# A two-layer cross attention kernel on 8 cores: engine orders and PSUM banks rearranged, transposes of x 0 ahead of the first product with query weights

## The diff under test

The orders of TensorE, VectorE, ScalarE and GpSimd are written anew, and the bank of nearly every product. On TensorE, the transposes of x 0 move from behind the keys of source 1 to in front of the product of keys 0 with the query weights, and the transposes of x 1 in front of the second such product. Some operations change engine: C 0 (the centering matrix scaled by the second norm's weights), the copy of W1, the copies of transposed probabilities 0 and 1, of transposed x 3, of layer 1 contexts 1 to 3, the norming of fside 2 and one key bias go to VectorE; the norming of ctx 3, the copies of t 2, yvT 3, chi 0, x1T 1 and layer 1's transposed probabilities 3 go to ScalarE; the norming of probabilities 0 goes from VectorE to GpSimd, and layer 1's transposed probabilities 1 from ScalarE to VectorE. Semaphores follow. Loads and their order stay. Products and transposes are the same ones. The order of the two groups "keys 0, transposed bias rows" on TensorE is the same in both kernels.

```diff
-B1_BANK, M_BANK, W1_BANK, C1_BANK, WR_BANK, MEAN_BANK, BIAS_BANK = 1, 0, 4, 3, 6, 0, 2
-K_BANK = (0, 3)
-A_BANK = (2, 6)
...
+B1_BANK, M_BANK, W1_BANK, C1_BANK, WR_BANK, MEAN_BANK, BIAS_BANK = 0, 1, 2, 3, 5, 0, 4
+K_BANK = (1, 4)
+A_BANK = (3, 7)
...
+R1_SCALAR = ((1, 1), (2, 0), (3, 0))
+R1_VECTOR = ((0, 0), (0, 1), (1, 0), (2, 1), (3, 1))
...
-            root_x(3)
             root_yv(2)
             shift_yv(2)
+            root_x(3)
             root_yv(3)
             shift_yv(3)
+            scale_fc()
+            norm_probs(0)
+            sum_bo()
             norm_probs(1)
-            sum_bo()
             mul_mean()
-            scale_fc()
-            low_W(0)
             mul_bf()
             norm_probs(2)
+            low_W(0)
             mul_b0()
...
             warm_exp()
-            make_C(0)
             make_C(1)
             copy_keys(0)
+            copy_xT(0)
             copy_A(0)
             copy_keys(1)
             scale_A(0)
-            copy_xT(0)
             copy_xT(1)
             copy_A(1)
+            copy_M()
             scale_A(1)
-            copy_M()
+            norm_ctx(0)
             norm_fside(0)
-            norm_ctx(0)
             copy_t(0)
+            copy_values(0)
             copy_yvT(0)
-            copy_values(0)
             copy_xT(2)
             norm_ctx(1)
             norm_fside(1)
             copy_t(1)
+            copy_values(1)
             copy_yvT(1)
-            copy_values(1)
+            copy_t(2)
             exps(0)
-            copy_xT(3)
+            copy_yvT(2)
             exps(1)
-            norm_fside(2)
             norm_fside(3)
-            copy_yvT(2)
-            copy_probT(0)
+            norm_ctx(3)
+            exps(2)
+            copy_yvT(3)
+            average_F()
+            high_ctx(0)
             high_W(0)
-            copy_probT(1)
-            average_F()
-            exps(2)
             high_ctx(1)
+            copy_probT(2)
             exps(3)
-            copy_probT(2)
+            high_ctx(2)
             acc_b0()
             acc_bf()
+            high_F()
+            high_o(0)
+            copy_biases()
             copy_probT(3)
-            high_o(0)
-            high_ctx(2)
             high_o(1)
-            high_F()
             high_ctx(3)
-            copy_biases()
             high_o(2)
-            key_bias(1, 0)
             copy_x1T(0)
-            copy_W1()
             key_bias(1, 1)
             high_o(3)
             key_bias(2, 0)
             copy_t1(0)
             key_bias(3, 0)
+            copy_x1T(1)
+            exps1(0, 0)
             copy_x1T(2)
-            exps1(0, 0)
+            exps1(0, 1)
             copy_t1(1)
-            exps1(0, 1)
             copy_x1T(3)
             copy_prob1T(0)
             exps1(1, 0)
...
             exps1(2, 0)
             exps1(2, 1)
             copy_ctx1(0)
-            copy_prob1T(1)
             copy_prob1T(2)
             exps1(3, 0)
             exps1(3, 1)
-            copy_ctx1(1)
-            copy_ctx1(2)
-            copy_ctx1(3)
+            copy_prob1T(3)
...
             warm_clock(6, bank[7][:, 0:128])
+            turn_x(0)
             multiply_A(0)
             keys(1)
-            turn_x(0)
             turn_A(0)
+            turn_x(1)
             multiply_A(1)
-            turn_x(1)
             multiply_M()
             turn_A(1)
             queries(0, 0)
...
             turn_yv(0)
             queries(1, 1)
             turn_x(2)
+            multiply_W(0)
             scores(0)
-            multiply_W(0)
             queries(2, 0)
+            values(1)
             turn_yv(1)
-            values(1)
             queries(2, 1)
+            multiply_W(1)
             scores(1)
+            turn_yv(2)
             turn_x(3)
-            multiply_W(1)
+            pe.wait_ge(tT_copied[2], 1)
             multiply_W1()
+            scores(2)
             queries(3, 0)
+            turn_probs(0)
             queries(3, 1)
-            turn_yv(2)
-            turn_probs(0)
-            pe.wait_ge(tT_copied[2], 1)
             turn_yv(3)
-            pe.wait_ge(tT_copied[3], 1)
             turn_probs(1)
-            scores(2)
             context(0)
             scores(3)
+            turn_mean()
             context(1)
+            turn_probs(2)
             project(0)
-            turn_probs(2)
-            turn_mean()
+            context(2)
             project(1)
             turn_o(0)
+            project(2)
+            turn_biases()
             turn_probs(3)
-            context(2)
-            turn_biases()
             turn_o(1)
+            layer1_offsets()
             context(3)
-            layer1_offsets()
-            project(2)
+            turn_o(2)
             fc(0, 0)
             fc(0, 1)
-            pe.wait_ge(bias_ready, 1)
             project(3)
-            turn_o(2)
             fc(1, 0)
             turn_x1(0, 0)
             turn_x1(0, 1)
             fc(1, 1)
             turn_o(3)
+            fc(2, 0)
             queries1(0)
-            fc(2, 0)
+            fc(2, 1)
             turn_x1(1, 0)
-            fc(2, 1)
+            turn_x1(1, 1)
+            scores1(0, 0)
             fc(3, 0)
-            scores1(0, 0)
-            turn_x1(1, 1)
             turn_x1(2, 0)
+            scores1(0, 1)
             turn_x1(2, 1)
             fc(3, 1)
+            queries1(1)
             turn_x1(3, 0)
-            scores1(0, 1)
-            queries1(1)
             queries1(2)
+            turn_probs1(0, 0)
             turn_x1(3, 1)
             scores1(1, 0)
-            turn_probs1(0, 0)
             scores1(1, 1)
             turn_probs1(0, 1)
             scores1(2, 0)
             scores1(2, 1)
             queries1(3)
+            turn_probs1(1, 0)
             context1(0)
-            turn_probs1(1, 0)
             turn_probs1(1, 1)
             turn_probs1(2, 0)
             scores1(3, 0)
...
             turn_probs1(2, 1)
             project1(0, 0)
             context1(1)
+            project1(0, 1)
             context1(2)
+            project1(1, 0)
             turn_probs1(3, 0)
-            project1(0, 1)
             turn_probs1(3, 1)
-            project1(1, 0)
             project1(1, 1)
-            pe.wait_ge(final_added, 1)
             project1(2, 0)
             context1(3)
             project1(2, 1)
...
+            def make_C(a):
+                dve.wait_ge(Wk_loaded[0], 16)
+                dve.wait_ge(idents_made, 1)
+                dve.tensor_scalar(C[a][:], center[:], col[:, G2 + a:G2 + a + 1], col[:, B2 + a:B2 + a + 1],
+                                  ALU.mult, ALU.add).then_inc(C_made[a], 1)
...
             measure_x(0)
             scale_x(0)
+            make_C(0)
             norm_x(0)
             measure_x(1)
             scale_x(1)
-            query_offset(0)
+            low_x(0)
             norm_x(1)
             measure_yv(0)
             low_A(0)
             scale_yv(0)
-            low_x(0)
             low_x(1)
             measure_x(2)
+            query_offset(0)
+            scale_x(2)
             low_A(1)
-            scale_x(2)
             measure_yv(1)
             query_offset(1)
             scale_yv(1)
             norm_x(2)
             measure_yv(2)
+            scale_yv(2)
+            low_x(2)
             measure_x(3)
-            low_x(2)
+            measure_yv(3)
             scale_x(3)
-            scale_yv(2)
-            largest(0)
-            norm_x(3)
-            measure_yv(3)
             scale_yv(3)
             norm_ctx(2)
+            largest(0)
+            norm_fside(2)
+            norm_x(3)
             largest(1)
             invert_sums(0)
+            copy_xT(3)
             low_x(3)
-            norm_ctx(3)
-            norm_probs(0)
+            copy_W1()
             invert_sums(1)
-            copy_t(2)
+            largest(2)
+            copy_probT(0)
             copy_t(3)
+            invert_sums(2)
             high_W(1)
+            copy_probT(1)
             bias_W()
+            low_ctx(0)
             low_W(1)
-            copy_yvT(3)
-            largest(2)
-            high_ctx(0)
-            low_ctx(0)
-            invert_sums(2)
+            center_F()
             largest(3)
             low_ctx(1)
+            key_bias_F()
             add_o(0)
             invert_sums(3)
-            center_F()
+            low_ctx(2)
             measure_out(0)
+            sum_biases()
             add_o(1)
-            sum_biases()
             scale_out(0)
             key_bias_parts()
-            key_bias_F()
-            low_ctx(2)
+            add_o(2)
             low_o(0)
+            copy_offsets1()
             low_o(1)
-            copy_offsets1()
             measure_out(1)
             low_ctx(3)
-            add_o(2)
+            scale_out(1)
             key_bias(0, 0)
+            measure_out(2)
             add_x1(0, 0)
             key_bias(0, 1)
-            measure_out(2)
```

(141 more changed lines are left out.)

4 lines of the change are left out of this document (2 added, 2 removed).

## The program it belongs to

```python
def cma(x1, x2, ...):
    x1n, x2n = ln(x1) * g1 + b1, ln(x2) * g2 + b2
    q, k, v = x1n @ Wq + bq, x2n @ Wk + bk, x2n @ Wv + bv
    attn = softmax(einsum('bqe,bke->bqk', q, k) * 256 ** -0.5)
    return einsum('bqk,bke->bqe', attn, v) @ Wo + bo

o = cma(x, ctx_512, ...) + cma(x, fside, ...) + x
x1 = (ln(o) * g + b) @ fc_W + fc_b + o
Q, K, V = x1 @ Wq1 + bq1, ctx_512 @ Wk1 + bk1, ctx_512 @ Wv1 + bv1
out = x1 + softmax(Q @ K.T * 256 ** -0.5) @ V @ Wo1 + bo1
```

## Baseline

| | before |
|---|---|
| time, median of 2 runs | 67.96 us (67.9 to 68.02) |
| profiled execution: its time, its span (slowest core) | 68.18 us, 66.4 us |
| spans of the cores | 65.4 to 66.4 us |
| TensorE (PE) busy | 60.0 us, 90%, 452 matmuls |
| VectorE (DVE) busy | 50.0 us, 75%, 177 instructions |
| ScalarE (ACT) busy | 41.3 us, 62%, 133 instructions |
| GpSimd (POOL) busy | 30.5 us, 46%, 59 instructions |

### Its profile

How to read it: one execution, slowest core, us unless ns; L and a number is a source line. 1 busy time by engine, 2 the same in 40 slices (tenths; PEclk the granted TensorE clock), 3 DMA queues, 4 the chain that set the end, 5 groups by cost and what they waited for, 6 DMA issues and landing times.

```text
span 66.4 us, 1449 instructions; the slowest of 8 cores (65.4 to 66.4 us)
## 1 busy us (share of the span) xinstructions
PE 60.0 (90%) x452; PEld 56.4 (85%) x452; DVE 50.0 (75%) x177; ACT 41.3 (62%) x133; POOL 30.5 (46%) x59
## 2 busy tenths in 40 slices
PE   4999649999999999999999999999999999999800
PEld 4998447799989999999999999999999989898400
DVE  0063767899998989998889899995988758649620
ACT  0763029578999999999798990028435389770100
POOL 5205140535839771999984539999830000000000
PEclk9999999999999999999999999999999999999997
DMA  0987999999999850000000000000000000002671
GB/s 0 262 153 184 289 333 308 327 294 313 254 335 297 310 217 25 0 0 10 0 0 0 0 0 5 0 10 0 0 0 0 0 0 5 0 0 102 214 264 62
DMA packets 3992, 7.59 MB, mean 114 GB/s; under 512 B 400, under 2 KB 1680, under 8 KB 3984
## 3 DMA queue, kind: packets, MB, share of 16 engines
q1 hardware_dynamic: 3552, 6.70, 32.2%
q10 hardware_dynamic: 432, 0.79, 4.6%
HBM read 6.44 MB, written 1.05 MB: 113 GB/s over the span
## 4 chain that ended last, share of the span: by engine, by line
PE 77%; DMA 11%; ACT 2%; DVE 1%; issue 1%; SPq 1%; DVEq 0%
PE bank L668 14%; DMA second<-in_all 11%; PE bank L661 9%; PE bank L663 9%; PE bank L662 9%; PE bank L812 5%; PE bank L799 5%; PE bank L874 5%; PE bank L766 5%; PE bank L857 3%; PE bank L780 3%; PE bank L868 3%; PE bank L841 3%; PE bank L805 3%; DVE X L1234 1%; PE bank L862 1%
## 5 line engine op out<-in xcount | busy, mean ns | idle before, releaser
L409 ACT ACTIVATE hi<-bank 128x512 fp32r<-128x512 f32 x8 | 4.8, 598 | 5.1 <-PE bank L766 5.0
L1067 DVE BATCH_NORM_STATS2 st<-X 128x6 f32<-128x256 f32 x8 | 3.0, 415 | 3.9 <-DMA X<-in_all 3.9
L675 PE MATMUL bank<-zeros 128*128 128x128 f32 x28 | 5.0, 349 | 1.0 <-POOL zeros L286 1.0
L989 DVE TENSOR_TENSOR lo<-bank,hi 128x512 fp32r<-128x512 f32 x8 | 5.4, 682 | 0.6 <-ACT hi L409 0.5
L532 ACT ACTIVATE prob<-bank,nmax 128x128 f32<-128x128 f32 x16 | 5.7, 374 | 0.0
L675 PEld LDWEIGHTS bank<-zeros 128*128 128x128 f32 x28 | 4.7, 262 | 1.0 <-POOL zeros L286 1.0
L372 POOL TENSOR_TENSOR X<-O,bias_row 128x512 f32<-128x512 f32 x4 | 5.1, 1294 | 0.0
L661 PE MATMUL bank<-Fhi,hi 128*128 128x258 f32 x16 | 5.0, 315 | 0.0
L661 PE MATMUL bank<-hi,Ahi 128*128 128x256 f32 x16 | 5.0, 312 | 0.0
L1204 DVE SCALAR_TENSOR_TENSOR X<-bank,orstd,X 128x257 f32<-128x257 f32 x8 | 3.8, 477 | 1.4 <-ACT X L569 1.0
L1234 DVE SCALAR_TENSOR_TENSOR X<-bank,ri,X 128x256 f32<-128x256 f32 x8 | 3.7, 479 | 1.4 <-PE bank L874 1.4
(11 more groups left out here) (151 smaller groups left out, 202.1 us busy)
## 6 DMA issues: line engine op xcount, KB each, us to landing
YV<-in_all SPq DMA_DIRECT2D x4, 256.0 KB, 9.6
X<-in_all SPq DMA_DIRECT2D x3, 256.0 KB, 9.4
value_w<-in_all SPq DMA_DIRECT2D x2, 384.0 KB, 10.8
out<-X SPq DMA_DIRECT2D x3, 256.0 KB, 2.9
row<-in_all SPq DMA_DIRECT2D x1, 640.0 KB, 13.8
WqT<-in_all ACTq DMA_DIRECT2D x2, 257.0 KB, 7.0
turned<-in_all SPq DMA_DIRECT2D x1, 512.0 KB, 14.5
Y1T<-in_all SPq DMA_DIRECT2D x1, 512.0 KB, 15.0
```

Source lines behind the costliest of these rows:

```text
L409: act.activation(dst, src, ACT.Copy, scale=scale).then_inc(s, 1)
L675: pe.matmul(unused, zeros[:], zeros[:], start=True, stop=True)
L989: dve.tensor_tensor(dst, src, high.bitcast(F32), ALU.subtract).then_inc(s, 1)
```

## Timing with the edit

The edit cost 2.8% of the run time.

The changed kernel takes 70.56 us (median of 11, 69.32 to 71.02) against 68.09 us (median of 10). Ratios in this document leave out executions more than 1.5% above the kernel's fastest one or with one die slower at a lower granted clock, while medians are over all; so taken, it takes 1.028 times the time of the kernel before, 95% interval 1.022 to 1.034. It is slower by almost 2 us by this ratio and by 2.5 us by the medians, since its fastest execution, 69.32 us, stands alone: the other ten take 70.01 us or more, and in each of them one core or more spans at least 68.0 us. The profiled execution took 70.21 us, its slowest core spans 68.4 us, and the cores no longer agree: 66.0 to 68.4 us, where the kernel before has 65.4 to 66.4.

What follows compares the result with a forecast made beforehand. It took TensorE to bound the kernel from 16 us on, with gain only in the head: nearly 0.6 us, part given back, net 0.4 us. It gave 67.96 - 0.4 as 67.5 us, range 67.0 to 68.3 us.

Steps and rivals of the forecast that it cites:

- at most small waits, none over 0.2 us: Later in the kernel, where work moves between ScalarE, VectorE and GpSimd and banks change hands: small waits, none over 0.2 us.
- the transposes of x 0 fit into idle time: In the head, in front of the first product with query weights: they hold 0.44 us of TensorE and fit where it waits.
- the second such product still starts near 10.72 us: In the head: transposes of A 0 and x 1 cover the keys' copy, so the second query-weight product keeps its start.
- the first split product comes 0.6 us sooner, 0.4 us net: In the head: layer 1 product M 0.43 us sooner, a 0.16 us wait gone; part given back, net 0.4 us.
- the low part of A 1 comes 0.2 us late for queries 0: In the head: on VectorE it moves behind a statistic and an offset of x; queries 0's second half waits some 0.2 us.
- TensorE bounds the kernel from 16 us on: From 16 us on: TensorE busy 8.00 of 8.00 and 12.00 of 12.00 us; same products, so the change can only lose.
- The norming of probabilities 0 on GpSimd: Later in the kernel: it takes 1.04 us on GpSimd, but its transposes come after more products, so at most small waits.
- the ending is the same work: At the kernel's end: last products, two additions and store are the same work as before.
- The way named for ending slower: Behind the new order: three in-order handovers each idle TensorE for a 1.04 us GpSimd norming, 70.7 us; slower by over 2%: 0.06.

## Afterwards

### Why the prediction was wrong

The main cause: C 0, the centering matrix that the first key product needs, was moved from ScalarE to VectorE, behind the statistics of x 0 and so behind x 0's load. That move alone, in the kernel before, cost as much as the whole change: 1.031 times its time (68.26 to 70.13 us). Undone in the changed kernel, it brought the time from 1.028 to 1.011 times the kernel before (69.00 us). TensorE, which had been kept busy with warming products up to then, idled 0.3 to 1.6 us for C 0, and a fixed row of key product, bias transposes, warming products and query-weight product follows. On some cores (one of eight in the changed kernel's profile, five of eight with the move alone) it also stayed on the 1.2 GHz level until 9 to 10.6 us, which every core of the kernel before had left by 7.1 us: twelve warming passes in 2.1 to 2.8 us instead of 1.5 to 1.9, the first query-weight product at 10 us instead of 7 to 8. The time is that of the slowest of eight cores, so one such core is enough. Why the move costs more in the kernel before (3.1%) than its undoing gives back in the changed one (1.7 points) is not settled; the number of cores on the lower level differs from execution to execution.

The second cause: the ending, from the last product to the end of the span, grew from 3.3 to 3.5 us to 3.8 to 4.8 us. A 16 KB packet of instructions is under way there when the last stores are issued, and an issue caught by it ends about 0.4 us after the packet. The Trainium skill, in "Runtime: NRT & Kernel Launch", section "Instruction fetch mechanics", says that the engines' instructions are refilled in 16 KiB blocks and that this is mostly hidden; the traces agree on the size, and here it was not hidden. With C 0 back on ScalarE, two cores with equal last products (62.16 us) differed by 1.7 us in span (66.7 and 65.0), by that packet alone as far as the trace shows. It is not always a held issue: with the ending's old order as well, one core issued both stores in 0.84 us, had the packet behind them, and still needed 5.1 us. Giving the last products their old order in the changed kernel (70.12 us), and issuing the last stores from ScalarE's queue with C 0 back (69.53 us), both left the packet there. That the packet goes with the long ending is shown; that it causes all of it is not, as one core needed 4.0 us with no packet on record. Which engine's instructions it holds, and what makes it come later in this program, is open; moving it on purpose was not tried.

Point by point:

- Said: work moves between engines, with at most small waits, none over 0.2 us. This is the step that failed and cost the time. The move of C 0 was in the diff and got no term of its own. The prediction looked for such waits only behind 16 us, though this operation is the first one on the path: the first key product waited 0.28 to 1.57 us for it, and the move alone cost 1.9 us. Behind 16 us the step held: the one wait that grew, for the copy of the last context, went from 0.13 to 0.25 us.
- Said: the transposes of x 0 fit into idle time in front of the query-weight product, the second such product still starts near 10.72 us, and the first split product comes 0.6 us sooner, 0.4 us net. This step failed too. The idle time was read on the slowest core, where the second key weights were 0.86 us late. Six of the eight cores had no such wait: their TensorE ran nearly without a gap from the first key product through the warming products to the second key product, so the transposes pushed work back instead of filling a hole. Then the transposes of x 1, now wanted earlier, waited for VectorE's norming of x 1, a wait that the prediction put at nothing. With C 0 back on ScalarE, where this step can be read by itself, the second query-weight product started 0.8 us later than before (11.04 against 10.23 us on average), and the first split product 0.1 us sooner (12.95 against 13.06) instead of 0.4. In the kernel before with the transposes alone in front, the shortest execution took 68.38 us, no faster than before. In the whole change the first split product came at 13.54 us on average, 0.5 us later. On one core it came 0.6 us sooner, but that core had waited 0.30 and 0.47 us for loads in the profile before, and did not after.
- Said: the low part of A 1 comes 0.2 us late for queries 0. No such wait appeared.
- Said: TensorE bounds the kernel from 16 us on, and the change can only lose there. Right, and it did not lose: 49.4 us from first split product to last product in both kernels. The norming of probabilities 0 on GpSimd held nothing up.
- Said: the ending is the same work. The same work, but 0.4 to 1.3 us longer by core, a term that the prediction put at nothing.
- The way named for ending slower (three handovers waiting for GpSimd, 70.7 us) had nearly the right size and the wrong place, which is luck. The sum has a slip without weight: 67.96 - 0.4 is 67.56 us, not 67.5.

That the new order holds an improvement is not shown. With C 0 and the ending's order put back, one execution took 67.26 us, below every one of the kernel before (67.81 us and more), and three took 69.12 to 69.78 us.

### What to carry to other kernels

Before work is moved between engines, ask of each moved operation what stands in front of it in its new queue and what load that waits for; in the first microseconds a 0.3 us operation can gate everything. Read an idle gap on all cores before spending it, since the page shows the slowest one and its gap may be a late load of that core alone. Products that only keep TensorE warm count as busy, yet real work put beside them takes time; and where a gap of over 0.5 us lay between them and the first real product, 9 of 16 cores were late in reaching the upper clock level.

### What the hardware showed

- A wait behind 3.4 to 3.8 us of warming products went with a late upper clock level, differently from core to core. In the eight profiles, 16 cores waited more than 0.5 us for C 0; nine of them (waits of 0.53 to 1.29 us) stayed on the lower level until 9 to 10.6 us. The other seven of the 16, and all 48 cores that waited less or not at all, were on the upper level by 7.1 us. The length of the wait does not decide: core 0 of the changed kernel waited 1.57 us and ran its next passes 0.11 us apart, core 7 waited 0.83 us and ran them 0.21 us apart. Core 0 had reached the upper level just before its wait and core 7 had not, but that alone does not decide it either: core 3 had not, waited 1.49 us, and then ran as core 0 did. The granted clock of the windows stayed at 1.00 through both. The Trainium skill, "TensorE: Matmul & The Clock Gate", section "What's actually happening", describes a gate that passes half the pulses until recent activity releases it, with a window that runs freely of the kernel's start; the differing cores agree with that.
- An instruction packet of 16 KB took 0.88 to 0.92 us in the ending of the kernel before. In the endings where it began later, from 0.3 us ahead of the end of the last product on, it took 0.88 to 2.42 us, and stores issued under it took up to 2.9 us for two instead of 0.84. On every core of the kernel before the span ended 3.18 to 3.22 us after the packet, and on every core of the changed kernel 2.55 to 2.71 us after it.
- The same program has this packet at different places on different cores of one execution: with C 0 back on ScalarE, at 62.80 us on core 3 and at 66.18 us, after the span, on core 4.
